# Attention over a history: half of the steps have their history turned by VectorE blocks and DMAs

## The edit

Ten steps (5, 7, ... 23) are no longer turned by TensorE. VectorE transposes their history in blocks of 32 by 32 with two instructions (`flip_blocks`), one three steps ahead and one two steps ahead; sixteen DMAs of 64 KB, from one place in the core's own memory to another, then put the blocks in their places in `hF` (`shuffle`), eight issued by SyncE and eight by GpSimd. ScalarE spreads the query of such a step over the same layout (`spread_query`, eight small copies), and VectorE multiplies in two parts of 1024 elements a partition. The first layer and the logits of such a step run over 512 and 256 columns instead of 500 and 250. The half turns that remain are dealt out so that one falls into each step (`turn_step`). On TensorE the second layer now stands ahead of the logits and of a second half turn; on VectorE the transposes stand ahead of the first layer's sum, and the first product of the next step behind the second activation. Query, masks and some weights share memory with the new buffers. The columns of a half are now split by position in the history (j) rather than by pair of groups.

```diff
+    T = 32
+    K = P // T
+    SLOTS = C * J * G * T
+    TURNED_BY_DMA = tuple(range(5, NF, 2))
+    FROM_SP = 8
...
+    def by_dma(n):
+        return n in TURNED_BY_DMA
+    TURNS = [(k, ab) for k in range(NS) if k not in TURNED_BY_DMA for ab in range(2)]
+    def turn_step(k, ab):
+        return k - 2 if ab == 0 and by_dma(k - 1) else k - 1
+    def turns_in(n):
+        return [(k, ab) for k, ab in TURNS if turn_step(k, ab) == n]
...
+        hF = sb("hF", [P, 2, K * SLOTS])
+        flip = sb("flip", [P, 2, K * SLOTS])
+        qhT = sb("qhT", [P, K * SLOTS])
...
+        def wait_shuffled(engine, n):
+            x = dma_order(n)
+            engine.wait_ge(shuffled[x % 2], 16 * FROM_SP * (x // 2 + 1))
+            engine.wait_ge(shuffled_p[x % 2], 16 * (K * K - FROM_SP) * (x // 2 + 1))
+        def shuffle(engine, n, first, last, landed):
+            x = dma_order(n)
+            engine.wait_ge(flipped, J * (x + 1))
+            if x == 0:
+                engine.wait_ge(qbk_done, 1)
+            if x >= 2:
+                engine.wait_ge(scores, n - 4 + 1)
+            for y in range(first, last):
+                i, j = y % K, y // K
+                engine.dma_start(hF[j * T:(j + 1) * T, x % 2, i * SLOTS:(i + 1) * SLOTS],
+                                 flip[i * T:(i + 1) * T, x % 2, j * SLOTS:(j + 1) * SLOTS]
+                                 ).then_inc(landed[x % 2], 16)
...
+                if by_dma(n - 2):
+                    shuffle(sp, n - 2, 0, FROM_SP, shuffled)
...
+            pool.wait_ge(query_turned, 2)
+            pool.memset(qn[:, :], 0.0).then_inc(qn_cleared, 1)
...
+                if n + 2 < NS and by_dma(n + 2):
+                    shuffle(pool, n + 2, FROM_SP, K * K, shuffled_p)
...
+                rows_ = per_set(n) * SJ
+                width = G * (P if by_dma(n) else rows_)
+                if by_dma(n):
+                    wait_shuffled(pe, n)
+                else:
+                    hT_stands(pe, n, 1)
                 at_least(pe, h2_sum, n - 1)
                 if n == 0:
@@ -409,12 +487,18 @@
                     pe.wait_ge(qbk_picked, 2)
                 into = bank[FIRST + n % 3]
                 for i in range(2 * C):
-                    if i == C:
-                        at_least(pe, qhT_ready, 2 * n + 2)
-                    x = hT[:, n % 2] if i < C else qhT
-                    for ab in range(2):
-                        ins = mm(into[ab * A:(ab + 1) * A, 0:width], w1T[:, i, :],
-                                 x[:, i % C, ab * 2 * W:ab * 2 * W + width], i == 0, i == 2 * C - 1)
+                    c = i % C
+                    if i >= C:
+                        pe.wait_ge(qhT_ready, 2 * n + (c if by_dma(n) else 1) + 1)
+                    for j in range(J):
+                        if by_dma(n):
+                            at = (dma_order(n) % 2 * K * SLOTS if i < C else 0) + (c * J + j) * G * T
+                            x = view(hF if i < C else qhT, at, [(T, G), (SLOTS, K), (1, T)])
+                        elif i < C:
+                            x = view(hT, (hT_slot(n) * C + c) * 4 * W + j * rows_, [(J * rows_, G), (1, rows_)])
+                        else:
+                            x = view(qhT, c * 4 * W + j * rows_, [(J * rows_, G), (1, rows_)])
+                        ins = mm(into[j * A:(j + 1) * A, 0:width], w1T[:, i, :], x, i == 0, i == 2 * C - 1)
...
+                rows_ = w // J
+                for r in range(2):
+                    for j in range(J):
+                        side = slice(j * A, (j + 1) * A)
+                        ins = mm(bank[into[j]][r * A:(r + 1) * A, 0:w], w2T[side, :],
+                                 view(h1, r * rows_, [(2 * rows_, 2), (1, rows_)], A, j * A))
+                        if r == 1:
...
+                        if by_dma(n):
+                            mm(bank[LOGITS][32 * g:32 * g + 32, 0:J * P], kq[:, c, n * G + g, :],
+                               view(hF, dma_order(n) % 2 * K * SLOTS + c * J * G * T + g * T,
+                                    [(G * T, J), (SLOTS, K), (1, T)]), c == 0, False)
+                        else:
+                            mm(bank[LOGITS][32 * g:32 * g + 32, 0:w], kq[:, c, n * G + g, :],
+                               hT_of(n, g // 2)[:, c, (g % 2) * w:(g % 2 + 1) * w], c == 0, False)
...
-                if here(-1):
-                    turn(n + 1, 0)
+                for k, ab in turns_in(n)[:1]:
+                    turn(k, ab)
                 if n == 0:
                     turn_rows()
                     prepare_bias()
                     first_masks()
                 if here(1):
                     turn_p(n - 1)
-                for t in done:
-
-                    pe.wait_ge(heads_ready, n - 1)
-                    block_values(t, bank[HEADS][:, D:2 * D], 0, BLOCKS[t][1] - BLOCKS[t][0], E, 0, True)
                 if n == 0:
                     pe.wait_ge(kq_kept_a, 2 * H)
                     pe.wait_ge(kq_kept_v, 2 * H)
                 if here(0):
+                    second_layer(n)
+                for t in done:
+                    pe.wait_ge(heads_ready, n - 1)
+                    block_values(t, bank[HEADS][:, D:2 * D], 0, BLOCKS[t][1] - BLOCKS[t][0], E, 0, True)
+                for k, ab in turns_in(n)[1:]:
+                    turn(k, ab)
+                if here(0):
                     logits_of(n)
-                    second_layer(n)
-                if here(-1):
-                    turn(n + 1, 1)
...
+            def spread_query(n, half):
+                if half == 0:
+                    act.wait_ge(qn_cleared, 1)
+                    if dma_order(n) > 0:
+                        act.wait_ge(qhT_ready, 2 * (n - 2) + 2)
+                pieces = [(e, i, max(e * SJ, i * T), min((e + 1) * SJ, (i + 1) * T))
+                          for e in range(E) for i in range(K) if max(e * SJ, i * T) < min((e + 1) * SJ, (i + 1) * T)]
+                for e, i, r0, r1 in pieces[:4] if half == 0 else pieces[4:]:
+                    ins = act.copy(view(query_n, i * G * T + r0 - i * T, [(K * G * T, C), (T, G), (1, r1 - r0)]),
+                                   view(qT, n * GB + e, [(B, C), (E, G), (0, r1 - r0)]))
+                ins.then_inc(qn_ready, 1)
...
-                if here(-1):
-                    take_turned(n + 1, 0)
+                if by_dma(n + 1):
+                    spread_query(n + 1, 1)
+                for k, ab in turns_in(n)[:1]:
+                    take_turned(k, ab)
                 if n == 0:
                     keep_rows()
                     keep_masks(0)
                     keep_masks(1)
+                if here(0):
+                    add_b2(n)
                 for t in range(NB):
                     if n == BLOCKS[t][1] + 2:
                         take_values(t, bank[HEADS][:, D:2 * D], (BLOCKS[t][1] - BLOCKS[t][0]) * GB)
-                if here(0):
-                    add_b2(n)
-                if here(-1):
-                    take_turned(n + 1, 1)
+                for k, ab in turns_in(n)[1:]:
+                    take_turned(k, ab)
+                if by_dma(n + 2):
+                    spread_query(n + 2, 0)
...
+            def flip_blocks(n, j):
+                x = dma_order(n)
+                if j == 0:
+                    for ab in range(2):
+                        dve.wait_ge(ld_hist[n % RING][ab], 16 * (n // RING + 1))
+                    if x >= 2:
+                        wait_shuffled(dve, TURNED_BY_DMA[x - 2])
+                dve.transpose(view(flip, x % 2 * K * SLOTS + j * G * T, [(J * G * T, C), (SLOTS, K), (1, G * T)]),
+                              view(hist, (n % RING) * G * J * D + j * D, [(T, C * K), (J * D, G), (1, T)])
+                              ).then_inc(flipped, 1)
+            def times_query(n, part):
+                if by_dma(n):
+                    if part == 0:
+                        dve.wait_ge(qn_ready, 2 * dma_order(n) + 2)
+                        wait_shuffled(dve, n)
+                    dims = [(SLOTS, K), (G * T, J), (1, G * T)]
+                    dve.tensor_tensor(view(qhT, part * J * G * T, dims),
+                                      view(hF, dma_order(n) % 2 * K * SLOTS + part * J * G * T, dims),
+                                      view(query_n, part * K * G * T, [(G * T, K), (0, J), (1, G * T)]),
+                                      ALU.mult).then_inc(qhT_ready, 1)
+                    return
...
-                if here(0):
-                    add_query(n)
+                if by_dma(n + 3):
+                    flip_blocks(n + 3, 0)
+                if by_dma(n + 2):
+                    flip_blocks(n + 2, 1)
                 if here(1):
                     invert_sums(n - 1)
                 if here(0):
+                    add_query(n)
                     prelu1(n)
                 if n == 0:
                     keep_heads(H - 1)
                     pick_bias()
                     row_shifts()
```

(106 more changed lines are left out.)

## What the kernel has to compute

```python
B, S, D, A, H = 512, 50, 256, 64, 4           # rows, history length, width, hidden, heads
qe = broadcast(query[:, None, :], history.shape)
h = prelu(concat([qe, history, qe - history, qe * history], -1) @ W1.T + b1, a1)
h = prelu(h @ W2.T + b2, a2)
scores = where(mask, (h @ W3.T + b3)[..., 0], -inf)
interest = einsum('bs,bsd->bd', softmax(scores), history)
q, k, v = query @ Wq.T + bq, history @ Wk.T + bk, history @ Wv.T + bv     # split in 4 heads of 64
p = softmax(where(mask, einsum('bhqd,bhkd->bhqk', q, k) / 8, -inf))
mha = einsum('bhqk,bhkd->bhqd', p, v).reshape(B, D) @ out_w.T + out_b
z = concat([interest, mha], -1) @ Wo.T + bo
out = prelu(layernorm(z) * ln_w + ln_b, ao)
```

## Baseline

| | |
|---|---|
| time, median of three (lowest, highest) | 279.54 us (279.28, 279.99) |
| profiled execution, its own time | 279.47 us |
| its span | 277.7 us |
| granted TensorE clock | 1.0 of full speed |
| PE busy | 265.6 us, 96% |
| DVE busy | 165.6 us, 60% |
| ACT busy | 110.3 us, 40% |
| POOL busy | 62.0 us, 22% |
| DMA, queue of the loads | 29.0 MB, 31.5% of 16 engines |

### One profiled run, no edit

The page is one execution under the profiler, slowest core; times in us unless marked ns, Lnnn a source line. Parts: engine busy times, 40 slices in busy tenths (PEclk is TensorE's granted clock), DMA queues, the critical chain, the costliest instruction groups (busy, mean ns, idle before and its releaser), DMA issues.

```text
span 277.7 us, 5682 instructions
## 1 busy us (share of the span) xinstructions
PE 265.6 (96%) x2330; PEld 142.5 (51%) x2330; DVE 165.6 (60%) x365; ACT 110.3 (40%) x198; POOL 62.0 (22%) x88
## 2 busy tenths in 40 slices
PE   7899899999999999999999999999999999998992
PEld 6744445545544554554545455544555554455451
DVE  1976657537555754766567547655856566574633
ACT  2645354335334532542354334344543343353220
POOL 8100443000000005910000038200000194000540
PEclk9999999999999999999999999999999999999999
DMA  7999032440344224144432321544134020000000
GB/s 177 374 372 381 24 93 64 150 150 8 147 153 151 49 104 145 33 149 151 142 101 71 144 86 67 171 151 137 32 138 152 19 72 20 0 2 0 2 12 13
DMA packets 18189, 30.61 MB, mean 110 GB/s; under 512 B 2758, under 2 KB 4894, under 8 KB 18164
## 3 DMA queue, kind: packets, MB, share of 16 engines
q1 hardware_dynamic: 16174, 29.00, 31.5%
q0 software_dynamic: 272, 0.84, 0.9%
q10 hardware_dynamic: 1718, 0.41, 0.8%
HBM read 29.72 MB, written 0.52 MB: 109 GB/s over the span
## 4 chain that ended last, share of the span: by engine, by line
PE 86%; DVE 4%; issue 4%; POOL 3%; DMA 2%; SPq 0%; POOLq 0%; DVEq 0%
PE psum L377 66%; PE psum L393 16%; PE psum L495 3%; DMA wqT<-in_wq_t_dram 2%; PE psum L463 2%; DVE h L990 1%; POOL zn L329 0%; DVE heads L1031 0%; POOL y L338 0%; DVE qhT L983 0%; POOL rstd L327 0%; SPq L255 0%; POOL zn L340 0%; POOL zn L334 0%; DVE h L1004 0%
## 5 line engine op out<-in xcount | busy, mean ns | idle before, releaser
L759 ACT COPY hT<-psum 128x1000 f32<-128x1000 f32 (+1 forms) x52 | 50.9, 979 | 77.5 <-PE psum L393 76.6
L983 DVE TENSOR_TENSOR qhT<-hT,q_two 128x1000 f32<-128x1000 f32 (+1 forms) x52 | 62.1, 1195 | 11.3 <-ACT hT L759 8.9
L393 PE MATMUL psum<-ident,hist 125*128 125x125 f32 (+1 forms) x416 | 53.8, 272 | 0.0
L990 DVE TENSOR_TENSOR h<-psum,u 128x500 f32<-128x500 f32 (+1 forms) x26 | 17.4, 671 | 60.6 <-PE psum L377 60.6
L393 PEld LDWEIGHTS psum<-ident,hist 125*128 125x128 f32 (+1 forms) x416 | 44.5, 141 | 11.1 <-issue 10.9
L377 PE MATMUL psum<-hT,w1T 128*64 128x500 f32 (+1 forms) x208 | 47.4, 576 | 0.0
L377 PE MATMUL psum<-qhT,w1T 128*64 128x500 f32 (+1 forms) x208 | 47.3, 576 | 0.0
L317 POOL TENSOR_TENSOR masks<-other,own 128x250 f32<-128x250 f32 x25 | 16.7, 687 | 89.2 <-DVE small L1012 89.0
L377 PEld LDWEIGHTS psum<-qhT,w1T 128*64 128x64 f32 x208 | 14.9, 137 | 28.0 <-issue 25.6
L1004 DVE SCALAR_TENSOR_TENSOR h<-h,columns_c 128x500 f32<-128x500 f32 (+1 forms) x26 | 19.1, 735 | 15.8 <-ACT h L766 10.1
L377 PE MATMUL psum<-hist,p_w 125*32 125x256 f32 (+1 forms) x416 | 27.8, 385 | 0.3 <-DVE p_w L1023 0.2
(11 more groups left out here) (143 smaller groups left out, 246.7 us busy)
## 6 DMA issues: line engine op xcount, KB each, us to landing
hist<-in_history_dram SPq DMA_DIRECT2D x50, 512.0 KB, 4.6
hist<-in_history_dram SPq DMA_DIRECT2D x2, 300.0 KB, 3.7
query_n<-in_query_dram SPq DMA_DIRECT2D x2, 256.0 KB, 4.4
woT<-in_wo_t_dram SPq DMA_DIRECT2D x1, 512.0 KB, 11.8
rows_b<-in_rows_dram POOLq DMA_DIRECT2D x1, 384.0 KB, 6.3
out_dram<-y POOLq DMA_DIRECT2D x3, 120.0 KB, 5.0
w_n<-in_w_t_dram ACTq DMA_DIRECT2D x1, 256.0 KB, 5.5
wqT<-in_wq_t_dram SPq DMA_DIRECT2D x1, 256.0 KB, 6.2
```

The source lines that it names most:

```text
L393: ins = pe.transpose(bank[c][:, x * rows_:(x + 1) * rows_], hist[0:rows_, n % RING, 2 * ab + g, j, c * P:(c + 1) * P], ident[0:rows_, 0:ro ...
L759: act.copy(hT_of(n, ab), psum[:, 0:2, 0:width]).then_inc(hT_ready, 1)
L983: dve.tensor_tensor(view(qhT, ab * 2 * W, dims), view(hT, (n % 2) * C * 4 * W + ab * 2 * W, dims), q_two[:, :, at:at + count].unsqueeze(3) ...
L990: dve.tensor_tensor(h1[:, 0:count * SJ].rearrange("p (x s) -> p x s", s=SJ), bank[FIRST + n % 3][:, 0:count * SJ].rearrange("p (x s) -> p ...
```

## Timing with the edit

The edit saved 1.5% of the run time.

The changed kernel takes 275.23 us (275.05 to 275.47, four runs) against 279.41 us (278.86 to 279.99) for the one before in the same comparison: ratio 0.9851, 95% interval 0.9829 to 0.9873. It is faster by 4.2 us, or 1.5%, where 13 were forecast. That is clear of the noise, but a difference under 2% is called "same" here, the outcome that was given a chance of 0.02. The time lies just above the predicted range. The profiled execution has a span of 273.6 us.

What follows compares the result with a forecast made beforehand. TensorE's own work was taken to set the pace, 8.93 us a step. With part of its 17.6 us saving lost to waits, steps of about 8.3 us over 21 steps save 13 us: 266.5 us, range 261.5 to 274.5.

Steps and rivals of the forecast that it cites:

- waits that were forecast: TensorE waiting 0.1 us or more ahead of the second layer, VectorE's next sum perhaps late: steps about 8.3 us, not 8.93.
- some 7.3 of 8.3 us: VectorE's busy time per step once it also gets one block transpose, put at 1.2 us; the next sum may start late.
- TensorE's saving: Both half turns gone from ten of 26 steps, about 1.86 us each: 18.6 - 1.0 = 17.6 us, hence 262 us.
- The rivals named in the prediction: Block transpose costs twice the product, or the sixteen copies land too late for VectorE's product: about 287 us; slower 0.09.

## Review

### Why the prediction missed the size

The direction was right, the size was not: 266.5 us were forecast, with a range from 261.5 to 274.5, and 275.2 were measured. The miss of 8.7 us is a balance of three parts (by the spans, 9.0 us): 8.0 us for VectorE instructions stretched by GpSimd, 5.6 us in terms that the prediction put at nothing, and 4.6 us the other way, for waits that were forecast and did not come in that size.

**The main cause: VectorE, slowed by GpSimd.** The change takes 20 half turns from TensorE, as the prediction counted, and gives VectorE a transpose in each step. VectorE's second activation and its products, which have both inputs in the core's own memory, then coincide with GpSimd's additions of the masks. In a disturbed step the activation took 1.17 us instead of 0.74 and two products 3.13 instead of 2.30, 1.26 us in sum, and the step 9.21 us instead of 8.03. With the later masks left out, and no other change to VectorE's work, the kernel took 267.5 us instead of 275.2, and steps 5 to 25 took 8.0 us less (181.95 against 189.91). The kernel before had such moments rarely, since GpSimd made one mask a step, while VectorE was idle, and then waited; in the new one it is held back by the transposes it needs for its DMAs, makes two masks in a row later, and hits the products. With those DMAs given to SyncE, and so the masks mostly back in their place right behind VectorE's masking, now beside the transposes, the whole computation took 268.2 us; 4.0 us of that gain of 7.0 stand in steps 5 to 25, the rest at the end of the program. The other 4.0 us of the disturbance are still there, in the three steps in which GpSimd was late after finishing a block: two products took 3.93, 3.04 and 3.92 us instead of 2.30, and the steps were longer by 1.6, 0.7 and 1.6 us.

It takes both: the collision, and a VectorE without slack. With the new order, all half turns on TensorE and no transposes (a plain step is then 9.24 us long), two products met the same GpSimd work and became 1.65 us longer, and the step lost 0.49 us; with the transposes a stretch of 1.63 us cost 1.63 us.

**The step of the prediction that failed** is the one that put VectorE at "some 7.3 of 8.3 us" by its durations in the old trace. The sum took it that an instruction keeps its length when its neighbours move. The undisturbed lengths were right: the block transpose was put at 1.2 us and took 1.24, and VectorE's instructions of an undisturbed step add up to 7.38 us (6.71 us of the 8.06 are busy, since neighbours overlap a little). In the disturbed step they add up to 8.56 us. Beside this, the sum had no term for the start, the early steps and the end of the program, 5.6 us together.

**TensorE's saving was right.** The prediction worked out 17.6 us for a TensorE that never waits. In steps 5 to 25 the kernel without the later masks needs 17.55 us less than the one before (199.50 against 181.95). That it agrees so well is partly luck: TensorE did wait 0.11 us ahead of the second layer in such a step, as the prediction had said, and its own work was shorter by about as much (7.91 to 7.98 us busy where 8.05 follow from the prediction's terms).

**The waits that were forecast hardly lengthened the steps.** Steps of about 8.3 us were expected. Without the disturbance they take 8.02 to 8.09. By that alone the kernel would have been 4.6 us faster than forecast. It was more than used up by 5.6 us that the prediction left out: 0.8 in the early steps, 3.9 at the end and 0.9 at the start. So the kernel without the later masks came within 1 us of the forecast by two errors that cancel.

**The new order costs something where a step still has both half turns.** With no step turned by DMA, and the new order kept, the kernel took 288.2 us, 8.7 more than before. In a plain step 0.30 us are lost: 0.11 ahead of the second layer and 0.19 ahead of the second half turn, which waits for ScalarE. Three collisions of products and masks add 1.4 us. The prediction gave TensorE's early steps no cost; steps 1 to 4 cost 0.8 us together, the same with and without DMA turns behind them. So the turning by DMA is worth 13.0 us as it stands (288.2 to 275.2), and 20.0 us with all of its DMAs issued by SyncE (288.2 to 268.2), with the whole computation in both.

**The end is 3.9 us longer.** From the last first-layer sum to the end of the span it takes 20.11 us instead of 16.22. The last store is issued 5.8 us ahead of the end (267.82 of 273.6) and was 2.2 us ahead of it before (275.55 of 277.7). What the program waits for is GpSimd's closing DRAIN: it took 7.64 us, to 273.4, while SyncE was done with the store at 269.7. It took 7.64 us in all three kernels in which GpSimd issues the 80 DMAs, and 1.11 or 1.12 us before, with all of them issued by SyncE, and with none. That it goes with GpSimd's issuing is shown; what it does in that time is not. The stretch ahead of the first sum is 0.9 us longer; it differs between the changed kernels (0.3 to 0.9 us above the one before), and its cause was not sought.

**The rivals named in the prediction did not come true.** The transpose costs as much as the product of its size, and in the changed kernel no product of VectorE waited for a DMA. With all sixteen from SyncE some did, 3.5 us in all, in steps that had the slack for it.

### What to carry to other kernels

When work is moved onto VectorE until it is nearly full, look at what GpSimd does in the same moments and not only at VectorE's busy time: here 7.7 of 12 us were lost to additions that had cost next to nothing before. What holds back an engine that is off the critical path (here a wait for data ahead of a DMA issue) moves all of its later work in time, and onto other neighbours; give such DMAs to a queue that has nothing else to do, and leave GpSimd's arithmetic beside instructions with one input in memory. A new order of work should be priced for the steps that the main change does not touch, too, and so should the start and the end of the program: here they cost 4.8 us.

### What the runs showed of the hardware

- VectorE and GpSimd stretch each other. Two products that take 2.30 us alone took 3.13 beside two masks, and the masks 2.34 instead of twice 0.61; beside the end of a block's finishing and two masks the products took 3.93, and those masks kept their 1.19. An activation of 0.74 us that reads its input twice took 1.17. The Trainium skill, "SBUF — State Buffer", section "Who interferes with whom", says that a VectorE instruction with two inputs in SBUF contends with a GpSimd instruction that reads SBUF, and that one with a single such input does not, outside VectorE's two-port modes. By that rule, the traces agree on both sides: the transpose took 1.24 us beside a mask of 0.61, both as long as alone. The same section says that the port pair they share is an exclusive lock, and that the later one blocks fully. In sum the traces agree with that too: from the start of the stretched activation to the end of the products 4.23 us passed, and the lengths alone of the three and of both masks add up to 4.26 (0.74, 2.30, 1.22), as if they had run one at a time. For single instructions it is not settled, since GpSimd's spans are rough: the activation grew by 0.43 us, though the first mask is recorded only for its last 0.34.
- GpSimd's issuing of DMAs did not touch VectorE in these traces: beside eight issues (3.93 us) the sum, the first activation and the copy kept 0.68, 0.74 and 0.42 us. But GpSimd's DRAIN at the end of the program took 7.64 us in the kernels in which it issued these 80 DMAs, and 1.11 or 1.12 in the others. Each issue took 0.50 us on GpSimd and 0.59 us (median) on SyncE, and 64 KB landed 2.5 and 2.8 us after it.
- VectorE's transposes of 1024 four-byte elements a partition in blocks of 32 by 32 took 1.24 us, the two-input product of the same size 1.22.
- TensorE read the moving data in pieces of 32 elements at no visible cost: 592 ns for 512 columns, against 582 ns (medians) for 500 in one piece before.
